# Attention on one core: the value product of two pairs of heads as one portion of 32 products

**Trace summary.** How to read it: one execution, slowest core, us unless ns; L and a number is a source line. 1 busy time by engine, 2 the same in 40 slices (tenths; PEclk the granted TensorE clock), 3 DMA queues, 4 the chain that set the end, 5 groups by cost and what they waited for, 6 DMA issues and landing times.

```text
span 1161.9 us, 27165 instructions
## 1 busy us (share of the span) xinstructions
PE 1060.3 (91%) x10211; PEld 853.7 (73%) x10336; DVE 701.4 (60%) x1381; ACT 770.6 (66%) x1436; POOL 623.4 (54%) x470
## 2 busy tenths in 40 slices
PE   3988999999999999989999999998549999999995
PEld 2546777777777777767778557756549999999995
DVE  6735666666665666646664306436666787878772
ACT  3446888888888888868886343242318787887872
POOL 3836777788999877757773000000024455554523
PEclk9998999999999999989999999997559999999998
DMA  9398777799889897787771000010375878778852
GB/s 274 130 402 322 255 256 256 263 318 334 282 273 301 298 313 265 256 296 256 254 262 64 1 0 1 1 37 1 118 255 161 257 206 246 226 232 242 219 128 27
DMA packets 107237, 240.70 MB, mean 207 GB/s; under 512 B 14848, under 2 KB 55808, under 8 KB 107136
## 3 DMA queue, kind: packets, MB, share of 16 engines
q1 hardware_dynamic: 96032, 222.57, 55.9%
q0 software_dynamic: 11104, 16.71, 7.0%
HBM read 218.20 MB, written 18.94 MB: 204 GB/s over the span
## 4 chain that ended last, share of the span: by engine, by line
PE 71%; POOL 10%; DVE 6%; DMA 4%; issue 4%; ACT 3%; SPq 1%; DVEq 0%; POOLq 0%; ACTq 0%
PE ps L1036 22%; PE ps L784 16%; PE ps L727 8%; POOL arena_b L540 6%; PE ps L716 6%; PE ps L888 5%; PE ps L895 3%; PE ps L709 3%; POOL arena_b L547 3%; DMA k_parts<-arena_b 2%; SPq L347 1%; PE ps L690 1%; PE ps L866 1%; POOL MN L491 1%; DVE tail L1508 1%
## 5 line engine op out<-in xcount | busy, mean ns | idle before, releaser
L1466 DVE CUSTOM_DVE_ANT_0 arena_b<-ps,arena_b 128x1024 f32<-128x1024 f32 x256 | 304.1, 1222 | 213.1 <-PE ps L716 192.1
L1189 ACT ACTIVATE arena_pt<-ps 128x512 f32<-128x512 f32 x512 | 283.2, 600 | 70.8 <-PE ps L784 70.6
L540 POOL TENSOR_TENSOR arena_b<-arena_b,MN 128x1024 f32<-128x1024 f32 x128 | 274.3, 2143 | 14.0 <-DMA arena_b<-in_fside 12.5
L784 PE MATMUL ps<-consts,arena_b 128*128 128x128 f32 x2048 | 268.9, 279 | 0.6 <-POOL arena_b L547 0.6
L784 PEld LDWEIGHTS ps<-consts,arena_b 128*128 128x128 f32 x2048 | 226.0, 142 | 32.5 <-issue 26.8
L547 POOL TENSOR_SCALAR arena_b<-arena_b,rowmax 128x1024 f32<-128x1024 f32 x128 | 143.8, 1123 | 109.2 <-DVE rowmax L1466 108.8
L1175 ACT ACTIVATE arena_b<-arena_b,rowmax 128x512 f32<-128x512 f32 x256 | 186.5, 729 | 16.8 <-DVE rowmax L1466 16.8
L612 POOL DMA_INDIRECT out_rows<-ysb,ctxT x46 | 89.5, 1946 | 124.8 <-DVE ysb L1786 114.8
L727 PE MATMUL ps<-arena_pt,V 128*32 128x128 f32 x4096 | 139.0, 277 | 0.0
L727 PEld LDWEIGHTS ps<-arena_pt,V 128*32 128x32 f32 x4096 | 104.6, 110 | 46.1 <-issue 45.6
L597 POOL DMA_DIRECT2D out_rows<-arena_qk x1 | 0.8, 794 | 209.7 <-ACT arena_pt L1268 209.7
(11 more groups left out here) (245 smaller groups left out, 1749.7 us busy)
## 6 DMA issues: line engine op xcount, KB each, us to landing
arena_b<-in_fside SPq DMA_DIRECT2D x256, 512.0 KB, 4.7
arena_b<-in_e_w SPq DMA_DIRECT2D x46, 1024.0 KB, 5.6
q_parts<-arena_b SPq DMA_DIRECT2D x8, 512.0 KB, 6.7
k_parts<-arena_b SPq DMA_DIRECT2D x8, 512.0 KB, 8.8
QF<-q_parts SPq DMA_DIRECT2D x8, 512.0 KB, 6.8
QF<-k_parts SPq DMA_DIRECT2D x8, 512.0 KB, 10.3
QF<-q_parts SPq DMA_DIRECT2D x16, 256.0 KB, 5.2
QF<-k_parts SPq DMA_DIRECT2D x16, 256.0 KB, 5.2
```

What stands on the lines that cost most here:

```text
L540: tt(SC[:, j, :], SC[:, j, :], m.rearrange("p a k -> p (a k)"), ALU.add).then_inc(masked, 1)
L784: last = pe.transpose(ps[:, 4 + g % TBANKS, t * P:(t + 1) * P], SC[:, j, half * BLK + t * P:half * BLK + (t + 1) * P], ident)
L1189: go(PT[:, e, r, half * BLK:(half + 1) * BLK], ps[:, 4 + (16 * i + 2 * j + half) % TBANKS, :], ACT.Exp, scale=-1.0).then_inc(exp_done, 1)
L1466: v.tensor_tensor_reduce(out=SC[:, j, :], in0=ps[:, 2 * (j % 2):2 * (j % 2) + 2, :].rearrange("p a k -> p (a k)"), in1=SC[:, j, :], scale= ...
```

**Starting point.**

| What | Value |
|---|---|
| time, median of 3 | 1163.44 us |
| profiled execution: time, span | 1163.72 us, 1161.9 us |
| mean granted clock of TensorE | 0.955 |
| busy share of the span, PE / ACT / DVE / POOL | 91% / 66% / 60% / 54% |
| 200 to 300 us (attention), busy us of 100: PE / ACT / DVE / POOL | 98.25 / 84.10 / 61.49 / 83.80 |
| granted clock from 200 to 300 us | 1.00 |
| PV products (L727), busy | 139.0 us |

**Task.**

```python
q = (x @ Wq + bq).reshape(B, S, N_HEAD, HEAD_DIM).transpose(0, 2, 1, 3)
# k and v alike; HEAD_DIM = 16
scores = jnp.einsum('bhqd,bhkd->bhqk', q / math.sqrt(HEAD_DIM), k)
scores = scores + attention_bias
scores = jnp.where(src_mask, -jnp.inf, scores.astype(jnp.float32))
probs = jax.nn.softmax(scores, axis=-1).astype(v.dtype)
ctx = jnp.einsum('bhqk,bhkd->bhqd', probs, v)
```

**Change tried.** In the first pair of each quad of heads (j = 1 and j = 5) no PV product is done; in the second pair (j = 3 and j = 7) all four pieces, 32 products, are done behind its QK products. The waits stand where they stood, and the number of products is the same.

```diff
                         if j == 7 and not first:
                             pe.wait_ge(octcp_done, i + 1)
-                        for piece in (j % 4 - 1, j % 4):
+                        for piece in range(4) if j % 4 == 3 else ():
                             if j < 4:
                                 pv(prev_s, 1, piece)
                             else:
                                 pv(s, 0, piece)
```

**Predicted.** TensorE was taken to bound the attention, with 64 short periods each idling it 0.3 us: 19 us, at most 32 us with ScalarE's part, 2 or 3 us hidden or saved. Expected +19 us, 1182 us, range 1172 to 1192 us.

**Effect.** Change in run time: +0.43%.

The changed kernel takes 1169.3 us (median of 6 runs, 1166.75 to 1174.52) against 1163.55 us for the kernel before (6 runs). The ratio over all runs is 1.0043 with a 95% interval of 1.0023 to 1.0062 (the two medians alone give 1.0049): about half a per cent slower.

The account below looks back on a forecast made before the run.

Parts of the forecast that it names:

- what one portion in place of two gives back: At each change of products on TensorE: a few hundredths of a microsecond saved, with hidden waits 2 or 3 us together.
- The short period lasts 3.4 us, 0.3 us beyond TensorE's work, 64 times: QK waits for VectorE's maxima, about 3.4 us against 3.10 us of TensorE work; 64 x 0.3 = 19 us.
- The long period has 5.1 us of work: In periods with all PV products TensorE is the limit at about 5.1 us, so they can't win the loss back.
- ScalarE's wait adds 0 to 0.2 us, mostly overlapped: In the short period, ScalarE's 3.28 us per pair and three transpose banks add 0 to 0.2 us, mostly overlapping VectorE's wait.
- Some of it is hidden in waits that exist already: Across the attention, existing waits hide part of the loss; with the saved changes of products, 2 or 3 us together.
- The opposite outcome: Row maxima and three banks have slack; only saved changes show, 64 x 0.03 = 2 us, 1161.5 us; faster: chance 0.04.

**Why the prediction was wrong.**

The prediction said slower, by 19 us, to 1182 us, within 1172 to 1192. The kernel became slower, by 5.75 us, to 1169.3: right in direction and in the cause of the loss, wrong in size, and outside the range. The step that failed is the term for what one portion in place of two gives back: put at a few hundredths of a microsecond each, it measured 0.14 us, about 9 us in all.

In what follows, QK are the products of queries and keys of a pair of heads, and a period is the time from the start of one pair's QK to the start of the next pair's. The change makes short periods, without PV products (probabilities times values), alternate with long ones, which have all 32.

**The main cause.** QK writes the PSUM banks that VectorE must have read before. In a looped tile, one that is neither the first nor the last of its section, VectorE needs 3.38 to 3.45 us from the start of one QK to the earliest start of the next, and with no PV between them TensorE has only about 3.1 us of work (4.11 us less the 1.01 us of a portion), so it stands idle. Unrolling VectorE's loop over the query tiles alone shortened that round to 3.20 us, and the changed kernel fell from 1169.3 to 1160.15 us, under the 1164.4 us that the kernel before took on the same chip. The same unrolling left the kernel before where it was (1163.8 us). Putting 8 of the 32 products back into the first pair lifts TensorE's work in the short period to 3.66 us, and the loss is gone too (1161.6 us). In the changed kernel the loss in the short periods, 62 x 0.27 = 16.7 us, is larger than what the merged portions give back, 62 x 0.14 = 8.7 us, and so the kernel is slower.

**The short period lasts 3.4 us, 0.3 us beyond TensorE's work, 64 times.** Right in the main: 3.38 to 3.46 us in 46 of the 62 periods in which the change acts. It missed that VectorE runs the first and last tile of each section outside its loop, 0.18 us quicker, where 14 periods take 3.20 to 3.27 us, and it counted two periods too many. The mean is near 3.37 us, 0.27 us beyond TensorE's work: 16.7 us in place of 64 x 0.3 = 19.2, or 2.5 us less.

**The long period has 5.1 us of work, and one portion in place of two saves 2 or 3 us in all.** This is the step that failed: the mechanism was named and its term mis-sized. The long period measured 4.98 us. A portion of 16 products takes 1.01 us and one of 32 takes 1.88 us, not 2.02; with 8 products in the first pair and 24 in the second, the portions took 0.57 and 1.45 us. All four lie on 0.44 us for each 8 products plus 0.14 us for each portion, and with the 32 products of a pair in two portions on either side of QK each of these took 1.01 us again. Merging saved 0.14 us in each of 62 long periods, 8.7 us. From the length of one portion alone a fixed and a growing part can't be told apart, and the prediction took "a few hundredths"; but the trace of the kernel before has one portion of 32, behind its last QK, and it takes 1.89 us (632.14 to 634.03):

```profile
632.14 1.95 PE L727 MATMUL ps<-arena_pt,V 128*32 128x128 f32 x64
634.03 0.33 PE L830 MATMUL ps<-consts,XT 128*128 128x128 f32 x1
```

The Trainium skill, page "TensorEngine Tiling (Array Packing)", section Key Properties, says that "changing tiling mode (not just tile) drains the TensorE"; PV works in 32-column tiles, between QK, whose products have 64 rows, and the untiled transposes, so each portion adds a change of mode. The trace agrees in that a portion has a fixed cost (0.14 us); no run here changed the mode alone, so that the drain is its cause is not shown.

**ScalarE's wait adds 0 to 0.2 us, mostly overlapped.** Right, at 0: with each exponential of ScalarE done on half of its columns the transposes of the short period went from 1.97 to 1.80 us, yet the period stayed at 3.38 us and the time at 1170.2 us.

**Some of it is hidden in waits that exist already.** Right: 2.2 us, six longer periods of the kernel before that are missing after; each had a wait for VectorE of 0.20 to 0.60 us in front of a QK, which the long portion now fills. The prediction put this and the merging together at 2 or 3 us, where they came to 10.9, and its +19 us are 64 x 0.3 = 19.2 with nothing taken off.

Together: 19.2 - 2.5 - 8.7 - 2.2 = 5.8 us, against 5.4 us between the two spans and 5.75 us between the medians. The closeness is in part luck, as the start of the attention and the changes of section also differ between the two traces, by up to 2 us.

**The opposite outcome.** It was named as only the saved portions showing, 2 us. With VectorE's loop unrolled the change does end on that side, at a ratio of 0.9967 (0.9956 to 0.9978) to the kernel before, though not through slack that was there: two periods take 8.18 us against 8.22, and the short one, at 3.20 us, is still set by VectorE.

What stays open: unrolling takes away both the semaphore increment ahead of each row maximum and the loop's register instructions, and these weren't tried apart. The 0.07 us between the short periods of 3.38 and 3.45 us lie in VectorE's start (0.95 and 1.02 us after QK); their cause was not tried. Nor is it shown why the split into 8 and 24 products is 2 to 3 us faster than the kernel before.

**What to carry to other kernels.**

Work that fills the time between two uses of the same buffer is not free to move, even on the engine that bounds: compare what is left between the two uses with the round of whoever must read the buffer in between, and move only as much as keeps it above (3.66 us against 3.38 to 3.45 cost nothing here, where about 3.1 did). Before you size a merge of portions, measure portions of two lengths, so that the fixed part shows; here it was 0.14 us, worth nearly half of the expected loss, and the trace before had a portion of each length. TensorE's busy time says little on such stalls: it was 98.25 of 100 us before and 98.55 after while two periods grew from 8.22 to about 8.4 us. The Trainium skill, page "Perfetto Trace Analysis", section Identifying the Most-Contended Engine, calls matmul busy time a poor measure of how near a kernel is to the roofline; here it missed these stalls as well.

**What the runs showed of the hardware.**

- A looped row maximum on VectorE starts 0.95 us after QK starts, an unrolled one 0.77 us. The 0.18 us come at the first head of each pair alone, behind a wait; with the loop unrolled the kernel before stayed at 1163.8 us and the changed one went from 1169.3 to 1160.15 us.
- A portion of PV products (32-column tiles) costs 0.14 us by itself: 0.57, 1.01, 1.45 and 1.88 us for 8, 16, 24 and 32 products between QK (64 rows) and untiled transposes. It was the same for 16 between untiled mask products and QK (1.01 us) and for 32 between untiled products (1.89 us).
- A wait of TensorE for a PSUM bank can hide in the timeline within a group of transposes: 16 of them took 1.97 us in the changed kernel and 1.80 us with each of ScalarE's exponentials on half of its columns, with no idle time shown in either.
